# Storing image 0 in eight 1 MB pieces and reloading its places from GpSimd's queue

**Trace summary.** How to read it: one execution, slowest core, us unless ns; L and a number is a source line. 1 busy time by engine, 2 the same in 40 slices (tenths; PEclk the granted TensorE clock), 3 DMA queues, 4 the chain that set the end, 5 groups by cost and what they waited for, 6 DMA issues and landing times.

```text
span 205.0 us, 1224 instructions; the slowest of 8 cores (201.3 to 205.0 us)
## 1 busy us (share of the span) xinstructions
PE 153.0 (75%) x354; PEld 73.0 (36%) x354; DVE 72.4 (35%) x82; ACT 73.1 (36%) x89; POOL 4.9 (2%) x11
## 2 busy tenths in 40 slices
PE   1002439999999999999999999999999999700000
PEld 0000433444644454464445444544544454200000
DVE  5920010433223229722322674034239285400000
ACT  0076489762200089952005997300294000000000
POOL 8100000000000000000000000000000000000000
PEclk9999999988888888888888888888888888865555
DMA  5999999999999999999989999999999999999995
GB/s 163 275 297 313 323 329 345 339 339 352 321 344 336 339 326 369 371 353 360 329 213 275 285 329 323 376 387 364 353 352 329 342 355 358 352 358 348 324 360 203
DMA packets 6472, 67.18 MB, mean 328 GB/s; under 512 B 578, under 2 KB 578, under 8 KB 1602
## 3 DMA queue, kind: packets, MB, share of 16 engines
q1 hardware_dynamic: 6464, 67.11, 97.2%
q10 hardware_dynamic: 2, 0.00, 0.0%
HBM read 33.55 MB, written 33.55 MB: 327 GB/s over the span
## 4 chain that ended last, share of the span: by engine, by line
PE 74%; DMA 8%; ACT 2%; issue 2%; DVE 1%; SPq 0%; DVEq 0%; ACTq 0%
PE att L384 67%; DMA img<-x 8%; PE z_left L353 2%; PE z_left L358 2%; PE z_right L374 2%; ACT sum_junk L232 1%; PE z_left L366 1%; DVE img L306 1%; ACT prob L244 0%; DVE prob L299 0%; ACT tanh_q L239 0%; SPq L155 0%; DVE left_rep L287 0%; DVE half_q L292 0%; DVE inv_total L297 0%
## 5 line engine op out<-in xcount | busy, mean ns | idle before, releaser
L384 PE MATMUL att<-img,prob 128*128 128x512 f32 x256 | 137.7, 704 | 1.0 <-DVE prob L299 1.0
L384 PEld LDWEIGHTS att<-img,prob 128*128 128x128 f32 x256 | 56.2, 223 | 72.1 <-issue 72.1
L306 DVE SCALAR_TENSOR_TENSOR img<-att,img 128x1024 f32<-128x1024 f32 x32 | 39.2, 1224 | 79.4 <-PE att L384 79.4
L232 ACT ACTIVATE sum_junk<-img 128x2048 bf16<-128x2048 f32 x32 | 61.1, 1911 | 6.5 <-DMA img<-x 4.3
L250 ACT ACTIVATE gain<-z_right,half_bias 128x2 f32<-128x2 f32 x4 | 1.1, 262 | 57.9 <-PE z_right L374 57.9
L353 PE MATMUL z_left<-band_q,left_rep 128*128 128x256 f32 x16 | 6.3, 507 | 19.1 <-DVE left_rep L287 19.0
L321 DVE TENSOR_SCALAR img<-img,gain 128x4096 f32<-128x4096 f32 x8 | 18.5, 2350 | 0.4
L353 PEld LDWEIGHTS z_left<-band_q,left_rep 128*128 128x128 f32 x16 | 3.6, 244 | 22.2 <-issue 22.1
L287 DVE TENSOR_SCALAR left_rep<-ones,left_sum 128x128 f32<-128x128 f32 x8 | 2.6, 342 | 13.6 <-ACT sum_junk L232 13.6
L239 ACT ACTIVATE tanh_q<-z_left,half_bias 128x258 f32<-128x258 f32 x4 | 1.9, 477 | 15.0 <-PE z_left L358 15.0
L232 ACT ACTIVATION_READ_ACCUMULATOR sum_junk<-img 128x1 f32 x32 | 6.0, 188 | 0.0
(11 more groups left out here) (18 smaller groups left out, 13.3 us busy)
## 6 DMA issues: line engine op xcount, KB each, us to landing
img<-x SPq DMA_DIRECT2D x16, 2048.0 KB, 31.1
out<-img SPq DMA_DIRECT2D x12, 2048.0 KB, 29.2
out<-img SPq DMA_DIRECT2D x8, 1024.0 KB, 10.8
taps_row<-conv ACTq DMA_DIRECT2D x1, 0.0 KB
```

The lines of the kernel that those rows point to most:

```text
L232: nc.scalar.activation(sum_junk[:, :], img[:, n % SLOTS, FIRST_TILE[side] + t, s * SUM:(s + 1) * SUM], ACT.Copy, accum_out=into[:, t, s:s ...
L306: nc.vector.scalar_tensor_tensor(xl, att[:, (n * G + g) % GBUF], 1.0, xl, ALU.add, ALU.mult)\
L384: att_mm = nc.tensor.matmul(att[:, group % GBUF, d, :], prob[:, n % 2, c, d * P:(d + 1) * P], img[:, n % SLOTS, c, g * GC:(g + 1) * GC], s ...
```

**Old kernel.**

| what | before |
|---|---|
| time, median of 3 runs | 207.03 us (206.38 to 207.65) |
| the profiled execution's own time | 206.66 us |
| its span, slowest core (4) | 205.0 us |
| spans of all eight cores | 201.3 to 205.0 us |
| TensorE, VectorE, ScalarE, GpSimd busy | 153.0, 72.4, 73.1, 4.9 us |
| image transfers' share of the 16 DMA engines | 97.2% of the span |
| HBM read, written | 33.55 MB, 33.55 MB |
| mean rate over the span | 328 GB/s |

**Reference program.**

```python
def _L0_conv_ref(x, w_q, b_q, w_loc, b_loc):     # x: (32, 512, 64, 64) f32, K = 5 taps
    xl, xr = jnp.split(x, 2, axis=1)             # "left" and "right" half, 256 channels each
    g = jnp.mean(xl, axis=(2, 3)).reshape(N, 1, Ch)
    q = jax.nn.sigmoid(_conv1d(g, w_q, b_q))[:, 0, :]
    qk = q[:, :, None] * q[:, None, :]
    qk = jax.nn.softmax(qk.reshape(N, Ch * Ch), axis=-1).reshape(N, Ch, Ch)
    value = xl.transpose(0, 2, 3, 1).reshape(N, H * W, Ch)
    att = jnp.einsum('npc,ncd->ndp', value, qk).reshape(N, Ch, H, W)
    x1 = xl * att
    gl = jnp.mean(xr, axis=(2, 3)).reshape(N, 1, Ch)
    al = jax.nn.sigmoid(_conv1d(gl, w_loc, b_loc)).reshape(N, Ch, 1, 1)
    x2 = xr * al + xr
    return jnp.concatenate([x1, x2], axis=1) + x
```

**Modification.** Image 0 is stored in eight pieces of 1 MB: four of the left half (both tiles, 1024 positions each, in place of two pieces of 2048 positions) and, as before, four of the right half (one tile, 2048 positions each), which SP now issues without holding them to two in flight. The loads of image 3 are cut into the same eight pieces and are issued by GpSimd, each once the store of its own place has landed. SP waits for none of them and goes on to the stores of image 1. ScalarE waits ahead of each sum for the pieces that begin in it.

```diff
@@ -57,7 +57,7 @@
 
     def left_pieces(n):
 
-        step = (2 if n == N - 1 else 4) * GC
+        step = (2 if n == N - 1 or n + SLOTS < N else 4) * GC
         return [(lo, lo + step) for lo in range(0, HW, step)]
 
     def right_pieces(n):
@@ -67,10 +67,13 @@
 
     def load_pieces(n, side):
 
-        return [(0, HW)]
+        if n < SLOTS:
+            return [(0, HW)]
+        return left_pieces(n - SLOTS) if side == "left" else right_pieces(n - SLOTS)
 
 
     x_t = x[:, :, 0:TILES * HW].rearrange("n p (t c) -> n t p c", t=TILES)
+    x_p = x[:, :, 0:TILES * HW].rearrange("n p (t c) -> n p t c", t=TILES)
     out_t = out[:, :, 0:TILES * HW].rearrange("n p (t c) -> n t p c", t=TILES)
     out_p = out[:, :, 0:TILES * HW].rearrange("n p (t c) -> n p t c", t=TILES)
     FIRST_TILE = {"left": 0, "right": T}
@@ -118,6 +121,10 @@
         taps_ready = sem("taps_ready")
         loaded = {(n, side, t): [sem(f"loaded_{n}_{side}_{t}_{i}") for i in range(len(load_pieces(n, side)))]
                   for n, side in HALVES for t in range(T)}
+        for n in range(SLOTS, N):
+
+            for t in range(1, T):
+                loaded[n, "left", t] = loaded[n, "left", 0]
         left_stored = [[sem(f"left_stored_{n}_{i}") for i in range(len(left_pieces(n)))] for n in range(N)]
         right_stored = [[[sem(f"right_stored_{n}_{t}_{i}") for i in range(len(right_pieces(n)))]
                          for t in range(T)] for n in range(N)]
@@ -173,8 +180,6 @@
                 for t in range(T):
                     sp.wait_ge(right_done, n * T + t + 1)
                     for (lo, hi), stored in zip(right_pieces(n), right_stored[n][t]):
-                        if n + SLOTS < N:
-                            keep_step(stored)
                         sp.dma_start(out_t[n, T + t, :, lo:hi],
                                      img[:, n % SLOTS, T + t, lo:hi]).then_inc(stored, 16)
 
@@ -191,21 +196,23 @@
                     continue
                 store_left(n)
                 store_right(n)
-                if n + SLOTS < N:
-
-                    *landed, last = left_stored[n] + sum(right_stored[n], [])
-                    for stored in landed:
-                        sp.wait_ge(stored, 16)
-                    load(n + SLOTS, "left")
-                    load(n + SLOTS, "right", range(T - 1))
-                    sp.wait_ge(last, 16)
-                    load(n + SLOTS, "right", range(T - 1, T))
             for n in range(N):
                 for stored in left_stored[n] + sum(right_stored[n], []):
                     sp.wait_ge(stored, 16)
 
         @block.gpsimd
         def _(pool):
+            def reload(n):
+
+                for (lo, hi), stored, done in zip(load_pieces(n, "left"), left_stored[n - SLOTS], loaded[n, "left", 0]):
+                    pool.wait_ge(stored, 16)
+                    pool.dma_start(img[:, n % SLOTS, 0:T, lo:hi], x_p[n, :, 0:T, lo:hi]).then_inc(done, 16)
+                for t in range(T):
+                    for (lo, hi), stored, done in zip(load_pieces(n, "right"), right_stored[n - SLOTS][t],
+                                                      loaded[n, "right", t]):
+                        pool.wait_ge(stored, 16)
+                        pool.dma_start(img[:, n % SLOTS, T + t, lo:hi], x_t[n, T + t, :, lo:hi]).then_inc(done, 16)
+
             nc.gpsimd.memset(diag_words, 0.0).then_inc(diag_zeroed, 1)
             nc.gpsimd.memset(ones[:, :], 1.0).then_inc(ones_ready, 1)
             pool.wait_ge(diag_zeroed, 1)
@@ -214,6 +221,8 @@
                 nc.gpsimd.affine_select(out=diag[:, k], in_=diag[:, k], compare_op=ALU.not_equal, fill=1.0,
                                         base=PAD - k, pattern=[[P, T], [-1, CH]], channel_multiplier=1)\
                     .then_inc(diag_ready, 1)
+            for n in range(SLOTS, N):
+                reload(n)
 
         @block.scalar
         def _(act):
@@ -224,8 +233,9 @@
                 into = {"left": left_sum, "right": right_sum}[side]
                 for t in range(T):
                     for s in range(NS):
-                        if s < len(loaded[n, side, t]):
-                            act.wait_ge(loaded[n, side, t][s], 16)
+                        for (lo, hi), done in zip(load_pieces(n, side), loaded[n, side, t]):
+                            if s * SUM <= lo < (s + 1) * SUM:
+                                act.wait_ge(done, 16)
                         before = sums_through(n, side, t) + s
                         if before:
                             act.wait_ge(summed, before)
```

**Effect.** Change in run time: +2.1%.

The changed kernel took 211.46 us (median of 5 runs, 210.80 to 211.65) beside 207.04 us for the kernel before (206.38 to 207.65). The ratio is 1.0208, with a 95% interval of 1.0189 to 1.0228: 4.4 us slower. The profiled execution took 210.8 us, its span on the slowest core (7) was 209.2 us, and the eight spans were 206.8 to 209.2 us. Here and there an execution of a kernel is slowed on one group of four cores; the ratios leave such executions out, the medians do not.

The account below looks back on a forecast made before the run. The prediction took transfers to bound the kernel: of at most 4.8 us lost at SP's turn from stores to loads, a little over half comes back, 207.0 - 2.7 = 204.3 us, range 200 to 209.5.

Parts of the forecast that it names:

- The transfers bound the kernel, and the end follows them one for one: Whole kernel: DMA engines busy in all slices but first and last; less waiting ahead of the 25 us of stores moves the end.
- The slow stretch of the kernel before: Around SP's change from image 0's right stores to image 3's loads: 271 GB/s for 20 us, costing at most 4.8 us.
- Each load starts as its own store lands: From about 83 us on, loads start with further stores beside them and the queue never empties; about 2.7 us go.
- Smaller pieces, shorter rows, a second queue and slower reads: In image 3's loads: 1 MB pieces, a second queue and reads at 333 GB/s or less keep the rest of 4.8 us.
- The strongest way to the other side: From 80 to 120 us: loads beside stores cost, some 285 GB/s, 4.8 us more, end 212 us; slower by over 1% 0.17.

**Why the prediction was wrong.**

The prediction was 204.3 us, faster by 2.7 us; the kernel took 211.46 us, slower by 4.4 us (ratio 1.0208, 1.0189 to 1.0228). The main cause is that image 3's loads and the stores were under way side by side on two queues: from 80 to 160 us the rate fell from 336 to 313 GB/s at a DMA share of about 1, and every run that put the loads and the stores one behind the other had 335 or 336 GB/s and cost 0.5%.

- **The transfers bound the kernel, and the end follows them one for one: held.** The DMA engines are busy in both kernels until the last slices. The changed one moved 1.84 MB less from 80 to 160 us, 5.5 us at 336 GB/s, and 0.39 MB more in the next 20, 1.1 us; the difference is the 4.4 us. When the last product was made 8.8 us earlier, by taking image 3's sums from data already in SBUF with all transfers left on their queues and in their order, the ratio was 1.0227: the compute engines were not what ended later.
- **The slow stretch of the kernel before, 271 GB/s from 100 to 120 us, is a turn in which SP waits, worth up to 4.8 us, and a little over half comes back: this step failed.** With the eight loads put on SP's own queue, issued from 82.7 us on and so some 17 us ahead of the change from stores to loads, the slices there still showed 213, 266 and 256 GB/s, at a DMA share of 0.98 in the slowest window (187 GB/s), and the kernel took 205.16 us against 204.30 for the one before on the same chip. A busy share near 1 in a slow stretch was the sign that I passed over: before had 0.97 over the 20 us at 271 GB/s, which leaves about 0.6 us of idle time to win and not 4.8.
- **Each load starts as its own store lands, with further stores beside it, and the second queue keeps back only a part of the gain: this step failed too, and it is the main cause.** With loads and stores side by side on two queues the rate over 80 us fell from 336 to 313 GB/s, or packets were under way in an engine for 52.0 us per MB against 47.2. With the same eight loads on the same GpSimd queue but kept apart from the stores, the rate was 336 GB/s and the ratio 1.0046; with them side by side but issued by ScalarE, 321 GB/s and 1.0249, about a third of that loss from a slice in which the stores ran out. So the second queue costs when it is under way beside the first, whichever engine feeds it.
- **Smaller pieces, shorter rows, a second queue and slower reads keep back 2.1 of the 4.8 us: mis-sized, and one reading was wrong.** With the pieces and all loads one behind the other with the stores, on SP's queue or on GpSimd's, the kernel was 0.5% slower than before (1.0049 and 1.0046), about 1 us, and no gain stood against it. Side by side cost another 1.6 points, 3.3 us. The reads were taken to reach 333 GB/s at most; the slices ahead of the first store, issued at 49.3 us, already show 345 and 339.
- **The strongest way to the other side was named, and its 212 us came close partly by luck.** It said that loads beside stores cost, which the runs bear out. But it read the slow stretch of before as that cost, and the stretch was still there (137 and 278 GB/s in two slices) when no store was under way beside the loads. Its sum put all the loss into 80 to 120 us at 285 GB/s; measured was 313 over twice that length, and the stretch from 100 to 120 us by itself even went faster (315 against 271). A time slower by over 1% was given too small a chance, 0.17.

The Trainium skill, "DMA: Bandwidth & Descriptors", section "Queues, rings and completion order", says that each DMA engine takes packets from its queue rows in turn. The trace agrees: from 120 to 140 us SP's queue moved 451 packets and GpSimd's 449, of 8.4 and 5.5 KB, so that the loads got 2.45 of 6.23 MB, and one of 1 MB, issued at 102.5 us, took 31 us to land. This accounts for the late image 3; the fall of the sum of both, from 336 to 313 GB/s, is a second effect beside it.

What stays open is whether it is the opposite directions that cost or any two queues at work on the same engines: no run had two queues under way with loads alone or stores alone. Nor does any run say where the time is lost, in the DMA engines, at HBM or at SBUF. It is not shown either why the rate falls for some 15 us whenever stores give way to loads. The first loads of the kernel before, with no store ahead of them, climb in much the same way (275, 297, 313 and 323 GB/s in the second to fifth slice, beside 213, 275, 285 and 329 after the stores), so a part of it may belong to the start of a stretch of loads.

**What to carry to other kernels.**

Before a low rate is called a wait, read the DMA share beside it: at a share near 1 there is next to nothing to fill, and a reordering can only change how much moves while the engines are busy. In a kernel bound by its transfers, a second queue that puts loads beside stores buys an earlier issue and no capacity; here it cost 1.6 points more than the same loads kept apart. And a load that shares the engines lands late (31 us for 1 MB), all the more when its packets are the smaller ones, as the two queues moved equal numbers of them. Ask what hangs on such a load: with all eight held until 101 us and then issued beside image 1's stores, in place of one by one from 85 us on, the stores ran out and the kernel cost 13%.

**What the runs showed of the hardware that was not expected.**

- Loads on one queue beside stores on another cost 6 to 7% of the rate (313 to 318 against 336 to 340 GB/s over 80 us, on the eight cores), at a DMA share of 1.02.
- In the changed kernel the two queues moved packets one for one, though those of the stores were larger: 278 and 275 packets from 100 to 110 us, 281 and 285 in the next 10, 151 and 153 from 140 to 150 us; with ScalarE's queue in GpSimd's place 289 and 289 from 100 to 110 us. With the loads held until 101 us it was not so in every stretch (188 and 286 from 120 to 130 us on core 5).
- In each kernel that ran them one after the other, the rate dropped where stores give way to loads: one slice of 213 GB/s before, 213 with one queue and no gap in it, 137 with a wait of GpSimd's between them. Where loads give way to stores it rose, to 403 GB/s in the best slice of the kernel with one queue and 388 in that with GpSimd's loads apart.
- No effect of TensorE's granted clock on the time shows: from 60 to 80 us it was 0.81 on six of eight cores before and 1.00 (2.4 GHz) on all eight after, ahead of GpSimd's first load, and 0.50 (1.2 GHz) while TensorE stood still from 120 to 140 us. The kernel with the higher clock was the slower one. No run sets the clock apart from the rest.
